# Turning the inputs of two quantised products by DMA transposes instead of TensorE transposes and VectorE copies

### What does this kernel compute?

```python
def bitlinear158(x, w, b):
    xq = act_quant(rms_norm(x))      # round(x * 127 / max|x|) per row, then scaled back
    wq = weight_quant(w)             # values -1, 0, 1 times a scale
    return jnp.einsum('bsd,od->bso', xq, wq) + b

x = x + tanh(g_xattn) * attention(layernorm(x), ctx, mask)
h = silu(bitlinear158(layernorm(x), w1, b1))
h = gelu(h)
h = layer_norm(h, ln_g, ln_b)
x = x + tanh(g_ffn) * bitlinear158(h, w2, b2)
```

### What does the change do?

`q1` (one transfer for the four tiles of a group) and `q2` (one for each tile) are turned by DMA transposes on SyncE's queue, SBUF to SBUF, straight into `qT` and `q2T`. A DMA takes nothing off, so the added 1536 stays in the fp16 operands. It is taken out in the products: the column sums of the ternary weights times -1536 are accumulated in PSUM, for the first product through a row of `b1_rows` that was free, for the second by one more matmul of one row. The sums are made once, in step 0.

```diff
-        qT = sb("qT", [P, GT, DC, P], BF16)
+        qT = sb("qT", [P, GT, DC, P], F16)
-        q2T = sb("q2T", [P, GT, FC, P], BF16)
+        q2T = sb("q2T", [P, GT, FC, P], F16)
 # SyncE
+            def turn1(n):
+                sp.wait_ge(s_q1, (n + 1) * GT)
+                sp.dma_start_transpose(qT[:, :, :, :].rearrange("p t c s -> p (t c) s"),
+                                       q1[:, :, :].rearrange("p t d -> p (t d)")).then_inc(turned1, 16)
+
+            def turn(n, t):
+
+                if t < QUANT_V:
+                    sp.wait_ge(s_q2, n * QUANT_V + t + 1)
+                else:
+                    sp.wait_ge(s_q2g, n * (GT - QUANT_V) + t - QUANT_V + 1)
+                if n:
+                    sp.wait_ge(s_o, (n - 1) * GT + t + 1)
+                sp.dma_start_transpose(q2T[:, t, :, :], q2[:, t, :]).then_inc(turned2[t], 16)
...
             load(1)
+            turn1(0)
             load(2)
-            with sp.Fori(2, NG - 1) as n:
-                load(n + 1)
-                store(n - 2)
-            for n in range(NG - 3, NG):
+            turn1(1)
+            for n in range(NG):
+                for t in range(2):
+                    turn(n, t)
+                if n + 3 < NG:
+                    load(n + 3)
+                for t in range(2, GT):
+                    turn(n, t)
+                if n + 2 < NG:
+                    turn1(n + 2)
                 store(n)
 # GpSimd: row 0 of the parts carries -1536, the nine parts of the scale move up by one
+            pool.memset(r_part[:, :, 0:1], -MAGIC).then_inc(s_const, 1)
 # TensorE
-            def turn_q1(n, t):
-            def turn_q2(n, t):
+            def sum_w2():
+
+                pe.wait_ge(s_wT, 3)
                 for k in range(FC):
+                    last = pe.matmul(ps_o[0:1, 0:D], sum_col[:, :], w2T[:, k, :], start=(k == 0), stop=(k == FC - 1))
+                last.then_inc(s_w2s, 1)
+                for h in range(2):
+                    for c in range(DC):
+                        last = pe.matmul(ps_z[0:1, h, :], sum_col[:, :], w1T[:, c, h * HALF:(h + 1) * HALF],
+                                         start=(c == 0), stop=(c == DC - 1))
+                last.then_inc(s_w1s, 1)
 
             def result(n, t):
-                pe.wait_ge(s_q2T, n * GT + t + 1)
+                pe.wait_ge(turned2[t], (n + 1) * 16)
...
                 for k in range(FC):
-                    last = pe.matmul(ps, q2T[:, buf, k, :], w2T[:, k, :], start=(k == 0), stop=(k == FC - 1))
-                last.then_inc(s_o, 1)
+                    pe.matmul(ps, q2T[:, t, k, :], w2T[:, k, :], start=(k == 0), stop=False)
+                pe.matmul(ps, minus_row[:, :], w2_sums[:, :], start=False, stop=True).then_inc(s_o, 1)
 # VectorE
             def copy1(n):
-                dve.wait_ge(s_q1t, (n + 1) * GT)
-                dve.tensor_scalar(qT[:, :, :, :].rearrange("p t c s -> p (t c s)"),
-                                  ps_q.rearrange("p t c s -> p (t c s)"), MAGIC, None, ALU.subtract)\
-                   .then_inc(s_qT, 1)
                 dve.wait_ge(s_rt, n + 1)
                 dve.tensor_copy(rT[:, :, :], ps_r[0:KB, :, :]).then_inc(s_rT, 1)
-            def copy2(n, t):
+            def copy_w2_sums():
+                dve.wait_ge(s_w2s, 1)
+                dve.tensor_copy(w2_sums[:, :], ps_o[0:1, 0:D]).then_inc(s_w2sum, 1)
+                dve.wait_ge(s_w1s, 1)
+                dve.tensor_copy(b1_rows[0:1, :], ps_z[0:1, 0:2, :].rearrange("o b f -> o (b f)")).then_inc(s_w2sum, 1)
```

More of the change, by code:

```diff
@@ L175, in gated_xattn_ffn @@
         q2 = sb("q2", [P, GT, F], F16)
-        q2T = sb("q2T", [P, GT, FC, P], BF16)
+        q2T = sb("q2T", [P, GT, FC, P], F16)
+        sum_col = sb("sum_col", [P, 1], BF16)
+        minus_row = sb("minus_row", [1, P], F16)
+        w2_sums = sb("w2_sums", [1, D], F16)
         res = sb("res", [P, B, D])
@@ L187, in gated_xattn_ffn @@
         ps_v = ps_f[:, 1:3, :].rearrange("p b (t d) -> p (b t) d", t=2)
-        ps_q = ps_f[:, 0, :].bitcast(F16).rearrange("p (t c s) -> p t c s", t=GT, c=DC)
         ps_r = ps_f[:, 1, 0:GT * P // 2].bitcast(BF16).rearrange("p (t s) -> p t s", t=GT)
@@ L233, in gated_xattn_ffn @@
             ("s_vh", "s_rstdh", "s_ms2", "s_rrms2", "s_k2", "s_c2"))
-        s_q2, s_q2t, s_q2T, s_o, s_out, st_out = (sem(s) for s in
-            ("s_q2", "s_q2t", "s_q2T", "s_o", "s_out", "st_out"))
+        s_q2, s_w2s, s_w2sum, s_o, s_out, st_out = (sem(s) for s in
+            ("s_q2", "s_w2s", "s_w2sum", "s_o", "s_out", "st_out"))
+        turned1, s_w1s = sem("turned1"), sem("s_w1s")
+        turned2 = [sem(f"turned2_{t}") for t in range(GT)]
         def place2(n, t):
             if isinstance(n, int) and n == NG - 1 and t:
-                return ps_f[:, t - 1, :].bitcast(F16).rearrange("p (k s) -> p k s", k=FC), t, ps_z[:, t - 1, 0:D]
-            return ps_q2[:, :, :], t % 2, ps_o[:, 0:D]
+                return ps_z[:, t - 1, 0:D]
+            return ps_o[:, 0:D]
         def shared2(n):
@@ L307, in _ @@
             pool.memset(ones_row[:, :], 1.0).then_inc(s_const, 1)
+            pool.memset(sum_col[:, :], 1.0).then_inc(s_const, 1)
+            pool.memset(minus_row[:, :], -MAGIC).then_inc(s_const, 1)
             for tile, value in ((zero_g, 0.0), (eps_g, EPS), (power_g, -0.5), (scale_g, SCALE),
@@ L310, in _ @@
                 pool.memset(tile[:, :], value).then_inc(s_const, 1)
-            pool.memset(r_part[:, :, :], 0.0).then_inc(s_const, 1)
+            pool.memset(r_part[:, :, 1:KB], 0.0).then_inc(s_const, 1)
+            pool.memset(r_part[:, :, 0:1], -MAGIC).then_inc(s_const, 1)
             pool.memset(b1_rows[:, :], 0.0).then_inc(s_const, 1)
-            pool.wait_ge(s_const, 14)
+            pool.wait_ge(s_const, 17)
             def bias_parts():
@@ L365, in inverse_parts @@
                 pool.wait_ge(s_inv, n + 1)
-                pool.tensor_tensor(r_part[:, :, 0:3], bcast(inv_a1[:, :], PARTS), bcast(zero_g[:, :], PARTS),
+                pool.tensor_tensor(r_part[:, :, 1:4], bcast(inv_a1[:, :], PARTS), bcast(zero_g[:, :], PARTS),
                                    ALU.add).then_inc(s_rp, 1)
                 pool.wait_ge(s_rp, n * steps + 1)
-                pool.tensor_tensor(r_rest1[:, :], inv_a1[:, :], r_part[:, :, 0], ALU.subtract).then_inc(s_rp, 1)
+                pool.tensor_tensor(r_rest1[:, :], inv_a1[:, :], r_part[:, :, 1], ALU.subtract).then_inc(s_rp, 1)
                 pool.wait_ge(s_rp, n * steps + 2)
-                pool.tensor_tensor(r_part[:, :, 3:6], bcast(r_rest1[:, :], PARTS), bcast(zero_g[:, :], PARTS),
+                pool.tensor_tensor(r_part[:, :, 4:7], bcast(r_rest1[:, :], PARTS), bcast(zero_g[:, :], PARTS),
                                    ALU.add).then_inc(s_rp, 1)
                 pool.wait_ge(s_rp, n * steps + 3)
-                pool.tensor_tensor(r_rest2[:, :], r_rest1[:, :], r_part[:, :, 3], ALU.subtract).then_inc(s_rp, 1)
+                pool.tensor_tensor(r_rest2[:, :], r_rest1[:, :], r_part[:, :, 4], ALU.subtract).then_inc(s_rp, 1)
                 pool.wait_ge(s_rp, n * steps + 4)
-                pool.tensor_tensor(r_part[:, :, 6:9], bcast(r_rest2[:, :], PARTS), bcast(zero_g[:, :], PARTS),
+                pool.tensor_tensor(r_part[:, :, 7:10], bcast(r_rest2[:, :], PARTS), bcast(zero_g[:, :], PARTS),
                                    ALU.add).then_inc(s_rpart, 1)
@@ L407, in quantise2 @@
                     pool.wait_ge(s_c2, n * 2 + 2).then_inc(gate_q2, 1)
+                if not (isinstance(n, int) and n == 0):
+                    pool.wait_ge(turned2[t], n * 16).then_inc(gate_q2, 1)
                 pool.tensor_scalar(q2[:, t, :], h_y[:, t, :], c2[:, t:t + 1], MAGIC, ALU.mult, ALU.add).then_inc(s_q2g, 1)
@@ L486, in bias_rows @@
                     for j in range(PARTS):
-                        act.dma_start(b1_rows[PARTS * i + j:PARTS * i + j + 1, :].rearrange("o (k p) -> o k p", p=P),
+                        act.dma_start(b1_rows[PARTS * i + j + 1:PARTS * i + j + 2, :].rearrange("o (k p) -> o k p", p=P),
                                       b1_part[:, j, :]).then_inc(ld_rows, 16)
@@ L613, in turn @@
                     if not (isinstance(n, int) and n == 0):
-                        pe.wait_ge(s_qT, n)
                         pe.wait_ge(s_rT, n)
@@ L661, in hidden @@
                         pe.wait_ge(s_wT, 3)
-                    pe.wait_ge(s_qT, n + 1)
+                        pe.wait_ge(s_w2sum, 2)
+                    pe.wait_ge(turned1, 16 * (n + 1))
                     pe.wait_ge(s_rT, n + 1)
@@ L672, in hidden @@
                   .then_inc(s_z, 1)
-            def turn_q2(n, t):
[L675 to L681, removed]
-                for k in range(FC):
-                    last = pe.transpose(ps[:, k, :], q2[:, t, k * P:(k + 1) * P], ident16[:, :])
-                last.then_inc(s_q2t, 1)
+            def sum_w2():
+                pe.wait_ge(s_wT, 3)
+                for k in range(FC):
```

(41 more changed lines are left out.)

### Where does the old version spend its time?

The page is one execution under the profiler, slowest core; times in us unless marked ns, Lnnn a source line. Parts: engine busy times, 40 slices in busy tenths (PEclk is TensorE's granted clock), DMA queues, the critical chain, the costliest instruction groups (busy, mean ns, idle before and its releaser), DMA issues.

```text
span 208.7 us, 2270 instructions
## 1 busy us (share of the span) xinstructions
PE 130.6 (63%) x621; PEld 74.4 (36%) x626; DVE 140.0 (67%) x282; ACT 118.1 (57%) x206; POOL 116.6 (56%) x167
## 2 busy tenths in 40 slices
PE   0293844799823594985739869993969429300194
PEld 0372534247311041744521355472611027100172
DVE  1314499600289985399999672679995965889853
ACT  0337930156599875669873754495848693625000
POOL 5740024290016999764596977603999493790540
PEclk9997575557995555699695555578585556955559
DMA  3990042000032000003301000000110000200002
GB/s 113 322 371 24 2 126 78 3 3 0 0 104 97 0 0 0 3 0 119 108 25 50 0 0 0 0 0 0 50 51 2 0 2 0 72 28 0 0 3 101
DMA packets 8603, 9.70 MB, mean 46 GB/s; under 512 B 777, under 2 KB 8081, under 8 KB 8594
## 3 DMA queue, kind: packets, MB, share of 16 engines
q1 hardware_dynamic: 7712, 8.39, 11.8%
q10 hardware_dynamic: 882, 1.21, 1.6%
HBM read 7.48 MB, written 2.10 MB: 46 GB/s over the span
## 4 chain that ended last, share of the span: by engine, by line
DVE 29%; PE 23%; POOL 22%; issue 12%; DMA 7%; ACT 5%; SPq 1%; DVEq 0%; POOLq 0%
DMA w_in<-in_L_ffn_w_dram 7%; POOL h_y L401 5%; POOL x_c L337 5%; DVE amax L873 5%; POOL h_y L403 3%; DVE h_y L868 3%; PE ps_f L630 3%; POOL rstd_h L391 2%; PE ps_z L670 2%; DVE x L795 2%; ACT h_s L522 2%; PE ps_q L683 2%; PE ps_o L692 2%; PE ps_f L641 2%; DVE m_st L801 2%
## 5 line engine op out<-in xcount | busy, mean ns | idle before, releaser
L670 PE MATMUL ps_z<-w1T,qT 128*128 128x512 bf16 x59 | 27.6, 557 | 11.5 <-DVE rT L848 6.7
L510 ACT ACTIVATE h_s<-ps_z,a 128x512 f32<-128x512 f32 x32 | 20.9, 685 | 19.6 <-PE ps_z L671 19.5
L868 DVE SCALAR_TENSOR_TENSOR h_y<-h_y,rstd_h,lnb 128x1024 f32<-128x1024 f32 x16 | 23.6, 1514 | 9.6 <-POOL h_y L403 7.6
L683 PE MATMUL ps_q<-ident,q 128*128 128x128 f16 x104 | 11.0, 268 | 23.2 <-DVE q L891 21.2
L528 ACT ACTIVATE h_g<-h_y 128x1024 f32<-128x1024 f32 x16 | 16.8, 1054 | 10.3 <-DVE h_y L868 10.3
L692 PE MATMUL ps_o<-w2T,q2T 128*128 128x256 bf16 x104 | 17.9, 329 | 7.5 <-DVE res L907 7.5
L522 ACT ACTIVATE h_s<-h_g,nmu 128x1024 f32<-128x1024 f32 x16 | 18.2, 1137 | 6.5 <-DVE nmu L852 6.5
L403 POOL TENSOR_TENSOR h_y<-h_y,lng 128x1024 f32<-128x1024 f32 x8 | 20.5, 2562 | 0.7
L620 PE MATMUL ps_f<-ident,x_c 128*128 128x128 f32 x32 | 10.7, 437 | 13.9 <-DMA ctx_in<-in_ctx_dram 8.9
L408 POOL TENSOR_SCALAR q<-h_y,c 128x1024 f16<-128x1024 f32 x12 | 15.3, 1271 | 6.4 <-DVE c L886 5.7
L873 DVE TENSOR_REDUCE amax<-h_y 128x1 f32<-128x1024 f32 x16 | 18.8, 1206 | 0.0
(11 more groups left out here) (134 smaller groups left out, 301.1 us busy)
## 6 DMA issues: line engine op xcount, KB each, us to landing
x_in<-in_x_dram SPq DMA_DIRECT2D x4, 512.0 KB, 3.6
ctx_in<-in_ctx_dram SPq DMA_DIRECT2D x4, 512.0 KB, 4.8
w_in<-in_L_ffn_w_dram SPq DMA_DIRECT2D x2, 1024.0 KB, 13.9
out_dram<-res SPq DMA_DIRECT2D x8, 256.0 KB, 2.1
lng<-in_L_ffn_ln_g_dram ACTq DMA_DIRECT2D x1, 512.0 KB, 9.7
lnb<-in_L_ffn_ln_b_dram ACTq DMA_DIRECT2D x1, 512.0 KB, 9.4
b_rows<-b_part ACTq DMA_DIRECT2D x9, 2.0 KB
b_in<-in_L_ffn_b_dram ACTq DMA_DIRECT2D x1, 128.0 KB, 8.4
```

What stands on the lines that cost most here:

```text
L510: act.activation(h_s[:, t, h * HALF:(h + 1) * HALF], ps_z[:, i % ZB, :], ACT.Silu, scale=a1[:, t:t + 1]).then_inc(s_silu, 1)
L670: pe.matmul(z, qT[:, t, c, :], w1T[:, c, h * HALF:(h + 1) * HALF], start=(c == 0), stop=False)
L683: last = pe.transpose(ps[:, k, :], q2[:, t, k * P:(k + 1) * P], ident16[:, :])
L868: dve.scalar_tensor_tensor(out=h_y[:, t, :], in0=h_y[:, t, :], scalar=rstd_h[:, t:t + 1], in1=lnb[:, :], op0=ALU.mult, op1=ALU.add).then_i ...
```

### How fast was the old version?

| | |
|---|---|
| time, median of 3 | 209.92 us |
| span of the profiled execution | 208.7 us |
| TensorE busy | 130.6 us (63%) |
| VectorE busy | 140.0 us (67%) |
| ScalarE busy | 118.1 us (57%) |
| GpSimd busy | 116.6 us (56%) |
| TensorE transposes of `q2`, L683 (104 records) | 11.0 us |
| second product, L692 (104 records) | 17.9 us |
| chain that ended last | DVE 29%, PE 23%, POOL 22%, issue 12%, DMA 7%, ACT 5% |

### What was predicted before the run?

No single engine was taken to set the time, but a chain of waits between VectorE, GpSimd and TensorE. 7.6 + 10 + 3 + 4 - 5 gave about +19 us: 229 us, range 212 to 262.

### Faster or slower?

Slower: a run takes 4.0% more time than it did.

The changed kernel takes 220.05 us (median of 4 runs, 217.17 to 221.82) against 210.33 us (4 runs) of the kernel before: a ratio of 1.0404, 95% interval 1.0287 to 1.0522. A ratio leaves disturbed runs out, a median takes them all. The profiled execution has a span of 218.4 us, 9.7 us more than before.

A forecast was written before the change was run, and what follows sets the result against it.

The forecast's parts named there:

- the price of a transfer: SyncE's queue: 1,024 pieces at 51 ns on 16 engines, 4.6 us alone, 3.3 us more for each behind it.
- the loop: Looped steps 2 and 3: tile and group transfers stand behind a 1 MB load, +5 us for each step.
- the end: After the last quantising: four transfers in a row 14.5 us, product and finish about 1.8, instead of 8.7: +7.6 us.
- the step before it: The step after the loop, ahead of the last one: +3 us, with no separate reason given.
- The start: First two steps: +2 us each; the short setup for the column sums was named without a size.
- The saved copies: VectorE: 16 second-product and 4 first-product copies go, about 13.6 us, only some 5 us on the chain: -5 us.

The follow-up runs named there:

- the first experiments: Four variants of the changed kernel: no column sums 215.96 us; early constant-tile transfers 211.97; unused TensorE transposes kept 214.95; second product back on TensorE 215.20.

### Why was the prediction too high: the direction held, the price of a transfer and the clock did not?

The forecast was 229 us (212 to 262) with 85% for slower; the kernel went from 210.33 to 220.05 us. The time lies in the range and on the forecast side, but the loss of about 10 us is only half of the 19 us that the sum gave. The step that failed is the price of a transfer, and with it the waits put down for the loop (+10 us, where nothing was measured for them) and for the end (+7.6 us, measured +1.8).

The main cause of the measured loss is that the change lengthens stretches that have nothing beside them to hide it: the relay from quantising to product in the two draining steps, and the start of the first product. Together they are 6.0 of the 9.7 us between the two traces. With the 20 transfers still made, but taken from a constant tile and issued early so that nothing waited for them, the kernel took 211.97 us instead of 220.05; with the column sums left out it took 215.96 us; with both, 208.87 us, level with the kernel before at 209.92. The last two stretches show why: with the transfers free they took 26.07 and 7.56 us instead of 28.43 and 11.25. Beside these costs stands TensorE's clock: with 56 otherwise useless transposes ahead of the results of each draining step, the same two stretches became 3.2 us shorter (median of the kernel 216.83 us).

- **The price of a transfer** was the term that was mis-sized. The prediction took 51 ns for a piece of 256 bytes, from packets of 1.1 KB, and so 4.6 us for one transfer and 3.3 us more for each behind it. The pieces were nearly as assumed (1,056 packets a transfer instead of 1,024), but took 21 ns. A transfer landed 3.3 us after its issue, and the four of the last step were issued within 5.38 us, 1.35 us each. The packet time of large pieces was no price for small ones: it was more than twice what they took.
- **The loop.** I gave +5 us to each of the looped steps 2 and 3, because transfers would queue behind a 1 MB load. Only step 2 has such a load left to issue: two transfers behind it landed after 5.1 and 5.3 us, the four of step 3 after 3.2 to 3.3. But the stretch from the scores' maximum in step 2 to step 3 took 23.65 us with the transfers waited for and 23.64 us with none waited for: they cost nothing there, as VectorE and GpSimd had other work in between. Step 2 did get 2.04 us longer, and step 1 with the first half of step 2 1.36 us, but with TensorE at 1.2 GHz where it had been at 2.4 before: the attention readout took 3.78 us instead of 1.97.
- **The end.** Forecast +7.6 us after the last quantising, with 14.5 us for four transfers in a row; measured +1.8 (9.45 to 11.25 us), and +0.7 instead of +3 in the step before it. The four were issued in 5.38 us and each landed 3.2 to 3.3 us after its issue. Against the kernel whose transfers are issued early and waited for by nothing, the changed one loses 6.05 us in these two stretches; TensorE's turning and VectorE's copying had cost 3.55 us there, so the net loss is 2.5 us.
- **The start.** +4 us were set down for the first two steps without a reason, and the column sums, named as a short setup, had no term. The total was near by luck (3.48 us at the first product). That product waited for the sums, 1.21 us of them one copy of a single partition with 1,024 elements: it started at 42.46 us, at 42.76 with the transfers early, and at 39.98 with the sums left out, when it waited for the transfer of `q1` instead. So leaving the sums out gives 2.5 us back, and 1.0 us of the transfer shows behind them; with neither, the product started at 38.55 us, against 38.98 before the change.
- **The saved copies.** The view that most of VectorE's 13.6 us lay off the path agrees with the runs but is not proven by them: with both direct costs away, 12.9 us less of VectorE work left the median within about a microsecond of the old one (208.87 against 209.92 us). The last two stretches were 2.2 us shorter than before the change in that kernel, and the stretch from step 2's row maximum to step 3 was 2.2 us longer at a lower clock, so the low clock hid part of the gain.
- **The clock** was missing from the sum. In step 4 eight products took 1.03 to 1.91 us before, with the last two tiles at 2.4 GHz after the TensorE transposes had kept the engine busy; in the changed kernel TensorE was idle for 6.41 us waiting for the transfer, and every tile took 1.86 to 1.89 us at 1.2 GHz. With the 56 idle transposes ahead, the granted clock went to 1.00 and the tile to 1.05 us, and the last two stretches became 3.2 us shorter.

In the profiled pair the 9.7 us split into 3.5 us at the first product, 2.5 us in the last two stretches and 3.7 us between them, nearly all of it in step 2, around its readout. That last part goes with the clock, and its cause stays open. The readout took 1.97 us in the one trace of the kernel before, and 3.78 us in all seven traces of the changed kernel and its variants. It is not the missing transposes of `q2`: the kernel before had 2.4 GHz at 86.77 us, ahead of the first of them at 92.58, and the readout stayed at 3.78 us in the two kernels that had them back (214.95 us with all of TensorE's transposes kept and unused, 215.20 us with the second product as before). It is not a later start either: with both direct costs away the first product started earlier than before the change (38.55 against 38.98 us), and the readout still took 3.78 us. As there is one trace of the kernel before, chance is not excluded.

### What carries over to other kernels?

Moving work from busy engines to a DMA pays only where that work ends a wait; look first at the stretches where a pipeline fills and drains, since there the transfer's whole latency can be on the path (3.3 us here between quantising and the first product of the last step, where TensorE's turn and VectorE's copy had taken 1.9), while in the steady part of this kernel it was free. Count what goes with the trick, too: sums made once cost 2.5 us here because they stood right ahead of the first product. And when TensorE loses cheap work ahead of an important product, look at the granted clock of that window: in the draining steps here the slow clock was worth 3.2 us.

### What did the hardware show that was not expected?

- A transpose of 262 KB from SBUF to SBUF went in some 1,056 packets at 21 ns. It landed 3.0 to 3.4 us after its issue, 5.1 to 5.3 us with a 1 MB load ahead of it, and kept SyncE's sequencer at least 1.23 us, 1.28 in the median of the 16 of the second product. The Trainium skill, "VectorE: DVE Perf Modes", section The three transpose paths, gives 1309 ns for one 128x128 block by DMA; four transfers of eight blocks each were issued within 5.38 us here, so a block in such a row takes 0.17 us: taken as a price per block, that figure would be far too high here, and the measurement decides.
- TensorE transposes alone brought the clock up: after 12.8 us of idleness the engine ran only 56 fp16 transposes, 198.53 to 204.65 us, at 0.50, and from 204.5 us on it was granted 1.00. The Trainium skill, "TensorE: Matmul & The Clock Gate", Part 4: PE-mode transpose, says that the fast clock doesn't engage for them; this trace disagrees, and the measurement decides.
- One and the same program is granted different clocks: over the 13 runs of the kernel before beside the first experiments, the mean clock lay between 0.663 and 0.720, and the time between 205.91 and 214.98 us. The changed kernel's four runs had 0.609 to 0.627. The two ranges don't touch, while single stretches of 2.4 GHz come and go between executions, so a difference of 2 us in one stretch of one trace proves little by itself. The stretch from the first product to the row maximum of step 1 took 13.68, 12.14 and 9.31 us in three traces of kernels that do not differ up to there.
